# Beginning the third layer's first unit inside the second layer's last halves

## The edit

The first unit of layer 3 (unit 0: graph 0, sub-layer 1) becomes a generator with one stop, after four of its six products. Its first part runs ahead of layer 2's last half (which holds only the last graph's output projection, sum and layernorm), its second part after it. `halves` does this on every engine; SyncE's first part loads biases and two matrices as soon as layer 2's last head is weighted (`heads_full`). The first two graphs' x and adj are loaded in the last two full halves. The first sub-layer's three matrices are split in the last half that has heads, one chunk a step; the other three inside units 0 and 1. `rows` and `c` move over layer 2's `pT` and `probs`, small tiles get memory of their own, and layer 4's first matrices are loaded after pair 0 of layer 3.

```diff
+        self.rows = other.pT[:].rearrange("p a q n -> p (a q n)")[:, 0:SUBS * 5 * D].rearrange(
+            "p (s m d) -> p s m d", s=SUBS, m=5)
+        self.c = other.probs[:].rearrange("p a q n -> p (a q n)")[:, 0:QT * D].rearrange("p (q d) -> p q d", q=QT)
...
+SPLIT_AHEAD = 3
 def split_at(L, i, b, s):
-    return SPLITS.get((b, s)) if L.joined and isinstance(i, int) and i < 0 else None
+    if L.joined and isinstance(i, int) and i < 0 and (b, s) in SPLITS:
+        return (L.n, *SPLITS[b, s])
+    if L.leads and isinstance(i, int) and (i, b) == (PAIRS - 1, 1) and 0 <= s < SPLIT_AHEAD * KC:
+        return (L.n + 1, *divmod(s, KC))
+    return None
+HIGH, LOW_MIDDLE, LOW_END = range(3)
+def split_in(i, u, what):
+    if not isinstance(i, int):
+        return ()
+    return UNIT_SPLITS.get((what, i, u), ())
+UNIT_SPLITS = {(HIGH, 0, 0): ((0, 3),), (HIGH, 0, 1): ((0, 4), (0, 5)),
+               (LOW_END, 0, 0): ((0, 3),), (LOW_END, 0, 1): ((0, 4), (0, 5))}
...
-    if not following:
-        for steps in ends:
+    if not L.joins:
+        for steps in ends[:3]:
             drain(steps)
+        if L.leads:
+            first = following()
+            next(first)
+            drain(ends[3])
+            drain(first)
+        else:
+            drain(ends[3])
         return
...
+def unit_0(unit):
+    return unit(0, 0, (0, 0), (0, 1), None, None, False, False)
...
# SyncE
+                    if L.leads and isinstance(i, int) and i == PAIRS - 1:
+                        wait_apart(sp, kept, kept.at(graph(i, b), 1))
+                        wait_apart(sp, edge_ready, edge_ready.at(graph(i, b), 1))
+                        wait_apart(sp, x_full, x_full.at(graph(i, b), TURNS))
+                        load_next(b, still=GP)
...
+                def first_unit_of():
+                    select(L.n)
+                    sp.wait_ge(heads_full.h, heads_full.base)
+                    load_biases()
+                    for k in range(first + STAGES, end):
+                        load_matrix(k)
+                    yield
...
                     pair(0)
+                    for k in range(end, min(end + STAGES, len(all_mats))):
+                        load_matrix(k)
...
# TensorE, in unit
                         for k, (q, m) in enumerate(PRODUCTS):
                             if k == EDGES_AT:
+                                yield
+                                select(L.n)
                                 pe.wait_ge(delta_ready.h, delta_ready.at(g, QT))
-                                pe.wait_ge(att_free.h, att_free.at(g, -1))
+                                pe.wait_ge(att_free.h, att_free.base if first else att_free.at(g, -1))
...
+                            if isinstance(i, int) and i == 0 and u in (0, SUBS) and q == 0:
+                                pe.wait_ge(w_lo.h, w_lo.base + KC * (3 * s + m + 1))
...
-                    if not L.attn:
-                        pe.wait_ge(w_lo.h, w_lo.base + KC * len(L.mats))
...
# ScalarE, at the end of unit
+                    for of, m in split_in(i, u, HIGH):
+                        if m == SLOTS - 1:
+                            act.wait_ge(att_full.h, att_full.base)
+                        for c in range(KC):
+                            split(layers[L.n + of], m, c)
...
# VectorE, at the end of unit
                     if early:
                         normalise(i, chain, before)
+                    for of, m in split_in(i, u, LOW_END):
+                        for c in range(KC):
+                            split(layers[L.n + of], m, c)
```

More of the change, by code:

```diff
@@ L145, in __init__ @@
         self.attn = n != 2
-        self.joined = n == 1
+        self.joined, self.follows = n == 1, n == 2
         self.proj = n in (1, 3)
@@ L219, in alias, with alloc_small, alloc_units @@
             self.v_bias = o.folded[:].rearrange("p f q k -> p (f q k)")[:, 0:D]
-    def alloc_units(self, sb):
+    def alloc_small(self, sb):
+        n = "L2_"
+        self.norms = [*self.norms, Norm(sb, n + "sub_")]
+        self.rowmax, self.negmax = sb(n + "rowmax", [P, QT]), sb(n + "negmax", [P, QT])
+        self.total, self.dsum = sb(n + "total", [P, QT]), sb(n + "dsum", [P, QT])
+        self.diag, self.rdel = sb(n + "diag", [P, T]), sb(n + "rdel", [P, T])
+    def alloc_units(self, sb, other):
         n = "L2_"
@@ L224, in alloc_units @@
                                       for part in ("hi", "lo"))
-        self.norms = [*self.norms, Norm(sb, n + "sub_")]
         self.h = sb(n + "h", [P, T, D])
         self.hp = sb(n + "hp", [P, 3, T, D])
-        self.rows = sb(n + "rows", [P, SUBS, 5, D])
         self.e, self.delta = sb(n + "e", [P, QT, N]), sb(n + "delta", [P, QT, N])
         self.dT = sb(n + "dT", [P, 6, P])
-        self.rowmax, self.negmax = sb(n + "rowmax", [P, QT]), sb(n + "negmax", [P, QT])
-        self.total, self.dsum = sb(n + "total", [P, QT]), sb(n + "dsum", [P, QT])
-        self.diag, self.rdel = sb(n + "diag", [P, T]), sb(n + "rdel", [P, T])
         self.scr = sb(n + "scr", [P, P])
-        self.c = sb(n + "c", [P, QT, D])
+        self.rows = other.pT[:].rearrange("p a q n -> p (a q n)")[:, 0:SUBS * 5 * D].rearrange(
+            "p (s m d) -> p s m d", s=SUBS, m=5)
+        self.c = other.probs[:].rearrange("p a q n -> p (a q n)")[:, 0:QT * D].rearrange("p (q d) -> p q d", q=QT)
     def weight(self, part, m, c):
@@ L352, in pair @@
         for u, (this, nxt) in enumerate(zip(order, following), 1):
-            unit(i, u, this, nxt, before, last, u == hurried, u - 1 == hurried)
+            drain(unit(i, u, this, nxt, before, last, u == hurried, u - 1 == hurried))
             before, last = this, before
-    unit(0, 0, (0, 0), (0, 1), None, None, False, False)
     pair(0, (0, 0), None)
@@ L360, in units @@
     pair(PAIRS - 1, (1, -1), (0, 0))
-    unit(PAIRS, 1, None, None, None, (1, -1), False, False)
+    drain(unit(PAIRS, 1, None, None, None, (1, -1), False, False))
 def first_unit(i, n):
@@ L482, in build @@
             L.joins = n + 1 < len(layers) and layers[n + 1].joined
+            L.leads = n + 1 < len(layers) and layers[n + 1].follows
         weights = [sb(f"L_w_{part}", [P, SLOTS, KC, D], F32R) for part in ("hi", "lo")]
@@ L489, in build, with alloc @@
         layers[1].alloc_late(sb)
-        def alloc(fill):
+        layers[2].alloc_small(sb)
+        def alloc(fill, *others):
             with ExitStack() as own:
-                fill(lambda name, shape, dt=F32: own.enter_context(nc.sbuf_tensor(name, shape, dt)))
+                fill(lambda name, shape, dt=F32: own.enter_context(nc.sbuf_tensor(name, shape, dt)), *others)
         alloc(layers[1].alloc_early)
@@ L496, in build @@
         layers[3].alias(layers[1])
-        alloc(layers[2].alloc_units)
+        alloc(layers[2].alloc_units, layers[1])
         def enter(L):
@@ L579, in run @@
                 select(L.n)
+                if L.follows:
+                    body()
+                    continue
                 if not L.joined:
                     prepare()
-                if not L.attn:
-                    body()
-                    continue
-                halves(eng, L, body, parts[L.n + 1][1] if L.joins else None, start_leads)
+                halves(eng, L, body, parts[L.n + 1][1] if L.joins else parts[L.n + 1][0] if L.leads else None,
+                       start_leads)
             select(len(layers))
@@ L632, in load_biases, with load_next @@
                         sp.dma_start(dst, src).then_inc(b_loaded.h, 16)
[L634 to L638, removed]
+                def load_next(b, still=0):
+                    tiles = slice(QT * b, QT * b + QT)
+                    sp.wait_ge(stored[b].h, stored[b].at(of_parity(PAIRS - still, b), 0))
+                    sp.dma_start(L.x[:, tiles, :], dst_x[b][0]).then_inc(x_loaded[b].h, 16)
+                    sp.dma_start(L.adj[:, tiles, :], adj_v[b][0]).then_inc(adj_loaded[b].h, 16)
                 def prepare():
@@ L689, in half @@
                         store(i, b - 2)
-                        if L.n in (1, 2) and isinstance(i, int) and (i, b) == (PAIRS, 0):
-                            load_next(0)
                     yield
@@ L711, in pair @@
                             load_x(i, n)
+                def first_unit_of():
[5 more added lines that the diff above has]
+                    yield
                 def all_units():
+                    for b in range(GP):
+                        sp.wait_ge(stored[b].h, stored[b].base)
                     sp.wait_ge(x_full.h, x_full.at(first_unit(0, 0), KC))
@@ L723, in all_units @@
                     store(PAIRS, -1)
-                return prepare, half if L.attn else all_units
+                return (prepare, half) if L.attn else (first_unit_of, all_units)
             run(sp, program, (True, True, True, True))
@@ L757, in keep_residual @@
                         wait_apart(pool, ln_step, ln_step.at((i, UNITS, SUBS * n - 2), L.sum_steps))
+                    else:
```

(92 more changed lines are left out.)

## The program it belongs to

```python
# layer 2 (L1): attention, then an output projection
a = softmax(einsum('bnhd,bmhd->bhnm', x @ Wq.T, x @ Wk.T) * SCALE + adj)
x = layernorm(x + einsum('bhnm,bmhd->bnhd', a, x @ Wv.T + bv) @ Wo.T + bo)
# layer 3 (L2), for each of its two sub-layers (own wl, ws, wr, biases, g, beta)
u = einsum('bid,bjd->bij', h, h) / sqrt(D)
delta = softmax(u) * adj
attn = delta / (sum(delta, -1) + 1e-10)
hl, hs, hr = h @ wl.T + b_l, h @ ws.T + b_s, h @ wr.T + b_r
ctx = einsum('bij,bjd->bid', attn * upper, hl) + diag(attn) * hs \
    + einsum('bij,bjd->bid', attn * lower, hr)
h = relu((ctx - mean) / sqrt(var + 1e-12) * g + beta)
```

## Where the time went without the edit

| | before |
|---|---|
| time, median of 3 runs | 3643.57 us (3642.39 to 3646.05) |
| profiled execution: its time, its span | 3645.6 us, 3643.9 us |
| mean granted clock of TensorE | 0.985 of full speed |
| busy share of the span: TensorE, VectorE, ScalarE, GpSimd | 96%, 81%, 66%, 53% |

### One profiled run, no edit

The page is one execution under the profiler, slowest core; times in us unless marked ns, Lnnn a source line. Parts: engine busy times, 40 slices in busy tenths (PEclk is TensorE's granted clock), DMA queues, the critical chain, the costliest instruction groups (busy, mean ns, idle before and its releaser), DMA issues. The chain is left out here.

```text
span 3643.9 us, 100596 instructions
## 1 busy us (share of the span) xinstructions
PE 3510.1 (96%) x26752; PEld 3128.3 (86%) x26752; DVE 2944.6 (81%) x10104; ACT 2395.8 (66%) x7672; POOL 1928.6 (53%) x2700
## 2 busy tenths in 40 slices
PE   7999999999999999986999999999997999999998
PEld 6888888888888888876988889888886889888886
DVE  5888888888787787775888888888886878787877
ACT  5888888888888888872322223232324888888886
POOL 2222222237666676762545445454444667667765
PEclk9999999999999999997999999999998999999999
DMA  5555555555556555542001101101103555556563
GB/s 155 141 150 149 149 149 149 149 144 143 134 121 138 118 138 125 127 101 91 29 31 35 35 24 35 35 25 38 31 24 87 123 136 125 137 122 140 121 141 82
DMA packets 204177, 376.00 MB, mean 103 GB/s; under 512 B 31664, under 2 KB 138416, under 8 KB 203952
## 3 DMA queue, kind: packets, MB, share of 16 engines
q1 hardware_dynamic: 203952, 373.81, 41.4%
HBM read 96.87 MB, written 50.33 MB: 40 GB/s over the span
## 5 line engine op out<-in xcount | busy, mean ns | idle before, releaser
L1214 ACT ACTIVATE L_probs<-L_shifted,L_negmax 128x256 f32<-128x256 f32 x2304 | 1149.0, 505 | 93.2 <-DVE L_negmax L1423 87.0
L1423 DVE CUSTOM_DVE_ANT_0 L_shifted<-scores,L_edge 128x256 f32<-128x256 f32 x2304 | 877.2, 420 | 378.8 <-PE scores L956 265.2
L818 POOL TENSOR_TENSOR L_fold<-L_shifted 128x256 f32<-128x256 f32 x768 | 598.4, 779 | 424.2 <-DVE L_negmax L1423 355.6
L983 PE MATMUL probsT<-ident,L_probs 128*128 128x128 f32 x4608 | 697.9, 273 | 6.5 <-ACT L_pT L1227 4.2
L848 POOL TENSOR_TENSOR L_hp<-L_hp,L_rows 128x384 f32<-128x384 f32 x384 | 409.9, 1075 | 440.9 <-ACT L_hp L1273 436.7
L1227 ACT ACTIVATE L_pT<-probsT 128x512 f32<-128x512 f32 x960 | 563.3, 587 | 28.8 <-PE probsT L983 28.6
L983 PEld LDWEIGHTS probsT<-ident,L_probs 128*128 128x128 f32 x4608 | 533.7, 140 | 15.5 <-issue 7.1
L956 PE MATMUL scores<-L_kq_stack 96*128 96x256 f32 x2304 | 504.4, 300 | 16.9 <-DMA L_kq_stack<-L_kq_parts 9.5
L884 PE MATMUL proj<-L_w_hi,L_xT_odd 128*128 128x384 f32 x1728 | 490.7, 349 | 0.9 <-ACT L_hp L1273 0.7
L884 PE MATMUL proj<-L_w_hi,L_xT 128*128 128x384 f32 x1728 | 488.3, 348 | 2.3 <-DVE L_w_lo L1311 1.9
L1273 ACT ACTIVATE L_hp<-proj 128x384 f32<-128x384 f32 x384 | 188.4, 491 | 456.9 <-PE proj L884 456.4
(11 more groups left out here) (117 smaller groups left out, 7192.8 us busy)
## 6 DMA issues: line engine op xcount, KB each, us to landing
L_kq_stack<-L_kq_parts SPq DMA_DIRECT2D x768, 192.0 KB, 4.0
L_kq_stack<-L_kq_parts SPq DMA_DIRECT2D x768, 96.0 KB, 2.2
x_after<-y SPq DMA_DIRECT2D x96, 384.0 KB, 2.7
x_tiles<-x_after SPq DMA_DIRECT2D x96, 384.0 KB, 3.2
adj_tiles<-adj SPq DMA_DIRECT2D x128, 256.0 KB, 3.4
x_tiles<-x SPq DMA_DIRECT2D x32, 384.0 KB, 3.1
out<-y SPq DMA_DIRECT2D x32, 384.0 KB, 4.2
stage<-L_gnn_Wk SPq DMA_DIRECT2D x3, 576.0 KB, 9.2
```

What stands on the lines that cost most here:

```text
L818: g_.tensor_tensor(L.fold[:], L.shifted[:, h % NSH, :, 0:N // 2], L.shifted[:, h % NSH, :, N // 2:N], ALU.add).then_inc(fold_half.h, 1)
L983: mm = t_.transpose(pt_ps[h % 2][:, N * kt + P * q:N * kt + P * q + P], L.probs[:, h % NPB, q, P * kt:P * kt + P], ident[:])
L1214: ins = a_.activation(L.probs[:, s % NPB, q, :], L.shifted[:, s % NSH, q, :], ACT.Exp, scale=-1.0, bias=L.row_of(L.negmax, b, s, q), accum ...
L1423: ins = v_.tensor_tensor_reduce(L.shifted[:, h % NSH, q, :], sc_ps[h % 2][:, N * q:N * q + N], L.edge[:, QT * (n % GP) + q, :], 1.0, FMAX, ...
```

## Forecast, written ahead of the run

TensorE was taken to bound the kernel nearly everywhere, except for a 22.59 us standstill at the junction of layers 2 and 3. 27.5 - 1 - 3 - 1.5 = 22 us less gave 3621.5 us, range 3614 to 3629 us (8 in 10).

## Timing with the edit

Run time stayed within half a per cent, down by 0.35%.

| | before | after |
|---|---|---|
| time, median of 7 runs each | 3643.04 us (3639.77 to 3646.05) | 3630.46 us (3623.69 to 3636.03) |
| profiled execution: its time, its span | 3645.6, 3643.9 us | 3630.46, 3628.7 us |
| mean granted clock of TensorE | 0.985 | 0.988 |

The ratio of the times is 0.9965, with a 95% interval of 0.9953 to 0.9976: 12.6 us less. The change is faster, by little more than half of what was forecast, and the time lies just outside the range.

A forecast was written before the change was run, and what follows sets the result against it.

The forecast's parts named there:

- The standstill: Junction of layers 2 and 3: TensorE's 22.59 us standstill goes; scores near 1638, edges near 1651.7, 27.5 us less.
- The splits in the last half with heads: Layer 2's last half with heads: nine splits go in, and the half grows by about 3 us.
- The last layernorm on VectorE: Junction: VectorE must finish the last layernorm before unit 0's second part, which takes about 1 us of the gain.
- The splits at the end of unit 1: Layer 3, end of unit 1: splits stand ahead of the next xT on VectorE and cost about 1.5 us.
- The sum: Whole kernel: 27.5 - 1 - 3 - 1.5 = 22 us less, giving 3621.5 us.
- The prediction's own rival: Moved splits and late bias rows delay chains TensorE waits for, clock at half speed through unit 0: 3652 us; slower 0.03.

## Afterwards

### Why the prediction was right in direction and wrong in size

**The main cause.** The new order of work is worth 23 to 24.5 us, near the forecast of 22. But the change also moved the large buffers of the attention layers (`edge`, `kq_parts`, `kq_stack` and `shifted`, the stacks) from a multiple of 64 bytes to 32 bytes past one, since layer 3's small tiles now stand ahead of them, and that takes 11 to 13 us back in loops that the change does not touch. With 32 unused bytes that restore the multiple the changed kernel takes 3618.3 us instead of 3630.46; the kernel before with 32 unused bytes that destroy it takes 3648.24 us instead of 3641.65.

**The standstill: right.** Forecast was that TensorE goes straight from the tail's transposes to unit 0's, with scores near 1638 plus the growth of the half ahead, about 3 us. Scores began at 1641.14. From there to the edges 10.67 us plus about 3 us of output projection were forecast, 13.7 us; it took 1655.15 - 1641.14 = 14.0 us.

**The splits in the last half with heads: right.** About 3 us were forecast. The heads of layer 2's last graph took 25.8 us instead of 22.1, so the half grew by 3.7 us. (The tail's last transposes came 3.25 us later, but that mark also holds what the halves ahead lost or gained.)

**The last layernorm on VectorE: right, a little low.** About 1 us was forecast. The edges, 24.1 us earlier than before, waited 0.74 us for the sum that the layernorm starts from, and unit 1's scores, 22.5 us earlier than before, waited 1.33 us for the low part of xT: 1.5 us of the lead went there.

**The splits at the end of unit 1: right.** About 1.5 us were forecast. VectorE's 2.89 us of splits put the low part of xT back, and the way from unit 2's transposes to its scores grew from 2.53 to 3.80 us, by 1.3 us. In the changed kernel the transposes ran at a granted clock of 0.50 (the lower of its two levels) after 3.07 us of standing still, in 1.54 us; before, after 3.08 us, they had a granted clock of 1.00 and took 0.87 us. That did not set the time: with the small tiles put back over the stacks the transposes took 0.87 us too, and the same way took 3.81 us, with a longer wait for VectorE.

**The sum: the step that failed.** "27.5 - 1 - 3 - 1.5 = 22 us less" was taken as the whole. By unit 3 the profile has 21.0 us of it: the terms of the junction held. But the sum had no term for the memory moves, although the diff showed them: it took a tile's place in memory as free. Put alone into the kernel before, the moves cost 5.4 us (3647.68 against 3642.29); in the changed kernel undoing the shift of the stacks gains 11 us (3619.41 against 3630.46, with the kernel before at 3642.29 and 3643.04 beside them).

**The rivals.** The prediction's own rival was that the moved splits and late bias rows delay chains that TensorE waits for while the clock stays at half speed through unit 0, for 3652 us. It did not come: the chains cost the 3.7, 1.5 and 1.3 us above, and the granted clock was 0.63 from 1641 to 1645 us, at unit 0's scores, and 0.98 from there to 1655. Five no-operations that shift TensorE's code left the time of the kernel before at 3641.37 us, and two kernels with the same instructions, 32 unused bytes apart, differ by 12 us, so code places are not the cause. Moving only layer 3's tiles 32 bytes on, with the stacks at a multiple of 64, left the time at 3617.65 us, so layer 3's features, products and own weights, which lie over the stacks, are not either. The engines' instructions on the moved buffers do not take longer: on the mean, before and after, VectorE's read of `edge` and write of `shifted` is 420 ns, ScalarE's read of `shifted` 505 and TensorE's of `kq_stack` 300. The transfers from `kq_parts` to `kq_stack` (the split keys and queries) are left, the only ones that touch the stacks. The page of the profile has their median time from issue to landing; before and after:

```profile
L_kq_stack<-L_kq_parts SPq DMA_DIRECT2D x768, 192.0 KB, 4.0
```

```profile
L_kq_stack<-L_kq_parts SPq DMA_DIRECT2D x768, 192.0 KB, 4.1
```

It is 4.0 us in all five kernels whose stacks begin at a multiple of 64 and 4.1 in the three others, so it goes with the time. But so does the store of the result, neither end of which moved (`out<-y`, 4.2 us in the five and 4.3 in the three), and the queues' own work does not. The mean time of a 3072-byte packet in layer 4, averaged over the trace's packets, is 230 ns before, 221 ns after, 222 ns with the 32 unused bytes in the changed kernel, and 233 ns with 32 in the kernel before: short in one slow kernel and long in another. The Trainium skill bears on that order: "DMA: Bandwidth & Descriptors", section "How a descriptor splits into AXI transactions", says, by the vendor's account, that a descriptor which does not start at a multiple of 256 bytes still pays the bytes below its start. By its rule, an estimate from that page, 3072 bytes are 102 beats at the remainder by 256 before (192), 97 after (32), 98 with the 32 unused bytes in the changed kernel (64) and 103 with 32 in the kernel before (224). The trace agrees with that order, 230, 221, 222 and 233 ns; but the rule would have made the changed kernel no slower than before, so it is not what cost the time.

**What stays open.** Which access to the stacks loses the time is not shown. It is spread: between the same two matmuls of layer 4's loop, by their starts in the traces, five kernels with stacks at a multiple of 64 take 705.2 to 707.6 us and the three others 707.9 to 708.8. That is 2 us of the 11, and most other stretches differ by as little as like kernels do among themselves. One wait does separate the eight kernels: that of VectorE, ahead of the low part of `kq_parts`, for the high part that ScalarE writes. After, and with the 32 unused bytes in the changed kernel (busy us, mean ns of one; idle before it and its releasers):

```profile
L1468 DVE TENSOR_TENSOR L_kq_parts<-proj,L_kq_parts 128x256 fp32r<-128x256 f32 x384 | 161.5, 420 | 31.3 <-ACT L_kq_parts L1280 31.1
L1469 DVE TENSOR_TENSOR L_kq_parts<-proj,L_kq_parts 128x256 fp32r<-128x256 f32 x384 | 161.5, 420 | 25.6 <-ACT L_kq_parts L1281 24.1
```

It is 24.1 to 28.6 us in the five and 31.1 to 32.3 in the three. TensorE has it too: its 60 steps from the start of a tail's last transpose to that of the next product of keys or queries add up to 11.6 to 13.5 us in the five and 14.8 to 16.4 in the three. Both were singled out with the times already known, and neither holds all of the loss: they say where to look first and prove no cause. Nor is it shown why the same 32 bytes cost 5.4 to 6.6 us in the old order of work and 11 to 13 in the new. And all fast kernels here have the stacks at 64 past a multiple of 128, so a rule by 128 fits them as well.

### What to carry to other kernels

A change of order at a junction can be costed well from the timeline, wait by wait; but when a diff also adds or moves a tile, work out where the large buffers behind it now begin. Small tiles that take an odd number of 32-byte steps move every later buffer off its multiple of 64 (here ten tiles took 352 bytes, eleven steps): here 32 unused bytes were worth half of the gain. When a lead that the trace shows at one point is smaller at the end, compare it at marks along the loops, and run the kernel before with the moves alone.

### What the runs showed of the hardware that was not expected

- One unused tile of 32 bytes per partition ahead of the attention buffers made the kernel 6.6 us slower (0.20%, 0.11% to 0.29%), and one behind the small tiles made the changed kernel 12 us faster (3618.3 against 3630.46). The Trainium skill's "SBUF — State Buffer", section "Operand start alignment", asks only that an operand starts at a multiple of its element size, and says that its runs timed nothing; these runs do show a time.
- The 3072-byte packets from `kq_parts` to `kq_stack` took 230, 222 and 233 ns in three kernels of the old order of work that differ in the places of buffers alone (before; with all the moves of the change; with 32 unused bytes), and their order did not go with the kernel's time: 3642, 3648 and 3648 us.
- Products that follow each other without any wait stood 175.2 ns apart instead of 173.5 in units 0 and 2 of layer 3 in the changed kernel, but 173.7 in the kernel before with 32 unused bytes, which lost time as well, and 174.6 in the changed kernel with 32 unused bytes, which lost none; a pace of matmuls that changes by 1% need not be the cause that it looks like.
